# Cross layers of a four-layer attention program issued in half-batch blocks of two pairs of heads

**Profiler page.** One profiled execution on the slowest core, in us unless ns is written; L12 is line 12 of the kernel. 1 busy time (PEld: TensorE's weight loads), 2 busy tenths in 40 slices (PEclk: granted clock), 3 DMA queues, 4 the chain that ended last, 5 costly groups with the idle time before them and its releaser, 6 DMA issues.

```text
span 1431.3 us, 24249 instructions
## 1 busy us (share of the span) xinstructions
PE 1299.8 (91%) x8912; PEld 1016.8 (71%) x8912; DVE 826.7 (58%) x1900; ACT 741.6 (52%) x2037; POOL 542.9 (38%) x605
## 2 busy tenths in 40 slices
PE   6999999999879968999999779999997986786789
PEld 5777777777545546999999669999984655645637
DVE  4666666766559964666666636666664027728710
ACT  4655555555427855555555445555544245746640
POOL 3554545444349955222111222211102037538520
PEclk9999999999998997999999989999998998978989
DMA  6101010100010011111111001121001010000000
GB/s 245 47 25 49 25 49 25 49 25 27 3 60 0 2 61 45 38 38 46 63 42 38 8 30 45 38 68 38 9 1 59 0 59 1 1 16 1 1 0 30
DMA packets 15379, 50.41 MB, mean 35 GB/s; under 512 B 1824, under 2 KB 5152, under 8 KB 14240
## 3 DMA queue, kind: packets, MB, share of 16 engines
q1 hardware_dynamic: 15264, 48.87, 10.2%
HBM read 47.82 MB, written 1.05 MB: 34 GB/s over the span
## 4 chain that ended last, share of the span: by engine, by line
PE 80%; DVE 12%; ACT 3%; issue 2%; POOL 2%; DMA 0%; SPq 0%; DVEq 0%; POOLq 0%
PE pS L1610 13%; PE pT L1638 6%; PE acc L313 6%; PE acc L1689 6%; PE pC L376 5%; PE pT L363 4%; PE acc L1418 4%; PE pS L346 4%; PE pC L1674 4%; PE acc L332 4%; PE pS L1653 4%; DVE stats L1282 3%; PE acc L919 3%; PE acc L388 3%; PE heads_transposed L1125 2%
## 5 line engine op out<-in xcount | busy, mean ns | idle before, releaser
L1610 PE MATMUL pS<-split_sources,split_pair_weights 128*128 128x512 f32 x768 | 214.9, 416 | 15.2 <-POOL split_sources L1991 7.7
L663 POOL TENSOR_TENSOR probs<-probs,stats 128x512 f32<-128x512 f32 x128 | 130.4, 1040 | 182.1 <-DVE stats L541 182.1
L484 ACT ACTIVATE probs<-pS,stats 128x256 f32<-128x256 f32 x256 | 118.1, 473 | 135.8 <-DVE stats L536 135.8
L1610 PEld LDWEIGHTS pS<-split_sources,split_pair_weights 128*128 128x128 f32 x768 | 138.4, 193 | 42.4 <-POOL split_sources L1991 8.2
L1760 ACT ACTIVATE probsT<-pT 128x256 f32<-128x256 f32 x128 | 49.3, 385 | 199.7 <-PE pT L1664 199.7
L1927 POOL TENSOR_TENSOR split_pair_weights<-weights_a,split_pair_weights 128x1024 fp32r<-128x1024 f32 x16 | 35.1, 2192 | 280.1 <-ACT split_pair_weights L1769 280.0
L1689 PE MATMUL acc<-l_wo_parts,l_ctx_parts 128*128 128x256 f32 x768 | 122.9, 296 | 0.4 <-DVE l_ctx_parts L1865 0.4
L1638 PEld LDWEIGHTS pT<-l_wv_parts,split_sources 128*128 128x128 f32 x756 | 108.8, 192 | 17.1 <-ACT probsT L1760 5.7
L536 DVE TENSOR_REDUCE stats<-pS 128x2 f32<-128x512 f32 x128 | 82.4, 686 | 61.6 <-PE pS L346 61.5
L1638 PE MATMUL pT<-l_wv_parts,split_sources 128*128 128x256 f32 x756 | 113.1, 285 | 3.8 <-ACT probsT L1760 3.8
L313 PE MATMUL acc<-split_sources,split_pair_weights 128*128 128x512 f32 x372 | 102.1, 410 | 1.0 <-POOL split_pair_weights L650 0.7
(11 more groups left out here) (215 smaller groups left out, 2928.1 us busy)
## 6 DMA issues: line engine op xcount, KB each, us to landing
weights_a<-in_l_w SPq DMA_DIRECT2D x16, 771.0 KB, 4.3
weights_a<-in_l_w SPq DMA_DIRECT2D x16, 768.5 KB, 4.4
weights_b<-in_l_wo SPq DMA_DIRECT2D x16, 257.0 KB, 2.7
value_bias_rows<-in_l_bv SPq DMA_DIRECT2D x16, 256.0 KB, 4.5
w_fc<-in_l_w SPq DMA_DIRECT2D x4, 1024.0 KB, 6.0
bias_rows<-in_rows SPq DMA_DIRECT2D x1, 1536.0 KB, 13.3
x_residual<-in_x_dbl SPq DMA_DIRECT2D x2, 512.0 KB, 6.9
masked_scores<-in_ctx_dbl SPq DMA_DIRECT2D x2, 512.0 KB, 7.8
```

The source lines that it names most:

```text
L484: a = e.activation(self.E[:, n % 4, h, it, :], self.S[h][:, it, :], ACT.Exp, bias=self.st[:, 1, n % 4, h, it:it + 1], accum_out=self.st[:, ...
L663: e.tensor_tensor(self.E[:, n % 4, h, :, :], self.E[:, n % 4, h, :, :], self.st[:, 3, n % 4, h, :].unsqueeze(2).broadcast_to([P, 2, D]), A ...
L1610: mm = e.matmul(bank[:, :], self.w_qk[i % 2][kw][:, 1 - which, c, h * P:h * P + P], g.split[:, which, ks, c, half * HALF:half * HALF + HAL ...
```

**Old kernel.**

| | before |
|---|---|
| median of 3 runs | 1434.52 us |
| profiled execution | 1433.1 us |
| its span | 1431.3 us |
| TensorE busy | 1299.8 us (91%) |
| VectorE busy | 826.7 us (58%) |
| ScalarE busy | 741.6 us (52%) |
| GpSimd busy | 542.9 us (38%) |

**Computes.**

```python
def _cross_attention(q_in, kv_in, ...):                 # H = 16 heads of K = 128
    qh, kh, vh = (q_in @ wq + bq), (kv_in @ wk + bk), (kv_in @ wv + bv)   # split into heads
    kh = concatenate([kh, bias_k]); vh = concatenate([vh, bias_v])        # one learnt key and value
    weights = softmax(qh kh^T / sqrt(K))
    return (weights vh) @ wo + bo
x = x + _cross_attention(layer_norm(x), xf_1, ...)      # cross layer 1
x = x + _cross_attention(layer_norm(x), xf_2, ...)      # cross layer 2
x = x + gelu(layer_norm(x) @ w_fc1 + b_fc1) @ w_fc2 + b_fc2
```

**Modification.** The unit of work in the cross layers becomes a block: one pair of heads by half of the batches. The blocks go in the order pair 0 half 0, pair 1 half 0, pair 0 half 1, pair 1 half 1, then pairs 2 and 3, and so on, through both layers without the gap. A block's four projection groups are issued in the four steps ahead of its first unit, the first ten in an order of their own. The sums of batches 0 to 3 are complete eight units before those of batches 4 to 7, and the statistics, rows, transposes and copies of each two batches are issued inside the steps that follow; the same is done for the first normalisations, whose first half goes into the last six steps of layer 1's attention, and for the one ahead of the MLP, whose second half goes between the first products of the MLP. The first key projections are issued one in each of the last four steps of layer 1's attention; the first weights are rounded by ScalarE instead of GpSimd, at the start of that attention. Biases and learnt keys and values of all pairs come in one load. The MLPs compute the hidden values of four batches, their outputs, and then the other four; in the remaining normalisation stages two batches are transposed together. The other lines of the diff follow from this.

```diff
-        for b in range(B):
...
-            for c in range(KC):
-                src = g.hn[:, b % 4, c * P:c * P + P] if self.norm else g.x[:, b, c * P:c * P + P]
-                mm = e.transpose(self.banks[b % 2][:, c * P:c * P + P], src, g.ident)
-            mm.then_inc(self.t_full.sem, 1)
+        for c in range(GROUPS):
+            if c >= 2:
+                wait(e, self.done, 2 * c - 2)
+            self.transposes(e, c, self.banks[c % 2])
...
+        if self.cross:
+            self.cross.pool_first(e)
...
+        if self.cross:
+            for c in range(2):
+                self.n1.rstd_of(e, c)
+            for c in range(2):
+                self.cross.norms[0].rstd_of(e, c)
...
+            if self.cross and t >= self.R + 2:
+                self.cross.pe_key(e, t - self.R - 2)
...
+        if self.cross:
+            self.cross.act_first(e)
...
+            if self.cross:
+                first = self.cross.norms[0]
+                for c in range(2):
+                    if t == self.R:
+                        self.n1.statistics(e, c)
+                    if t == self.R + 1 + c:
+                        self.n1.finish(e, c)
+                        first.statistics(e, c)
+                    if t == self.R + 3 + c:
+                        first.normalise(e, c)
 
     def drained(self):
...
-        self.gT = g.big[:, :].rearrange("p (f t) -> p f t", f=8)
-        self.bO = [g.pS[0], g.pS[1], g.pT, g.pC]
+        self.gT = [g.big[:, 4096 * i:4096 * (i + 1)].rearrange("p (f t) -> p f t", f=8) for i in range(2)]
+        self.bF = [g.acc[0], g.acc[1], g.pS[0], g.pS[1]]
+        self.bO = [g.pT, g.pC]
...
-            for sem, value in (self.half_prev, self.prev)[half]:
-                wait(e, sem, value)
+            wait(e, self.norm.done, 4 * (half + 1))
...
                 if n >= 4:
                     wait(e, self.gelu, n - 3)
                 for c in range(KC):
-                    mm = e.matmul(g.acc[n % 4][:, :], g.w1[:, c, f * P:f * P + P],
+                    mm = e.matmul(self.bF[n % 4][:, :], g.w1[:, c, f * P:f * P + P],
                                   g.hT[:, c, half * HALF:half * HALF + HALF],
                                   start=c == 0, stop=c == KC - 1)
                 mm.then_inc(self.f_full.sem, 1)
-                n += 1
-        for b in range(B):
-            wait(e, self.gelu, 8 if b < 4 else 16)
-            if b >= 4:
-                wait(e, self.x, b - 3)
-            for f in range(8):
-                mm = e.matmul(self.bO[b % 4][:, 0:D], self.gT[:, f, b * P:b * P + P], g.w2[:, f, :],
-                              start=f == 0, stop=f == 7)
-            mm.then_inc(self.o_full.sem, 1)
+                if self.between and half == 0 and f in (1, 3):
+                    c = 2 + f // 2
+                    self.norm.transposes(e, c, g.acc[c])
+            if not self.between:
+                wait(e, self.norm.done, B)
+            for b in range(4 * half, 4 * half + 4):
+                wait(e, self.gelu, 8 * (half + 1))
+                if b >= 2:
+                    wait(e, self.x, b - 1)
+                for f in range(8):
+                    mm = e.matmul(self.bO[b % 2][:, 0:D], self.gT[half][:, f, b % 4 * P:b % 4 * P + P],
+                                  g.w2[:, f, :], start=f == 0, stop=f == 7)
+                mm.then_inc(self.o_full.sem, 1)
...
+            e.activation(self.gT[half][:, f, :], self.bF[n % 4][:, :], self.func,
+                         bias=self.b1[:, f:f + 1]).then_inc(self.gelu.sem, 1)
+            if self.between and n in (1, 3):
+                c = 2 + n // 2
+                self.norm.evacuate(e, c, g.acc[c])
...
-    N = PAIRS2 * B
-    HALF_N = N // 2
-    GAP = 3
-    ADD_STEP = [61, 63, 65, 67]
-    STAT_STEP = [61, 63, 65, 67]
-    NORM_STEP = [62, 64, 66, 68]
-    LN_STEP = [62, 64, 66, 68]
...
+    BLOCKS = 2 * PAIRS2
+    N = 4 * BLOCKS
+    STEPS = N + 3
...
+    FIRST_SCALE = [0, 2]
+    FIRST_STATS = [1, 3]
+    FIRST_ROWS = [3, 4]
+    ADD = [(57, 59, 65, 67), (121, 123, 129, 131)]
...
-        self.unit_at = {self.step(n): n for n in range(self.N)}
-        self.steps = range(self.step(self.N - 1) + 4)
-        self.groups_at = {}
-        for m in range(8, 8 * self.PAIRS2):
-            at = {68: 65, 69: 66, 70: 69, 71: 70}.get(m, m - 8 + (self.GAP if m >= 72 else 0))
-            self.groups_at.setdefault(at, []).append(m)
-        order = list(range(8)) + [m for t in self.steps for m in self.groups_at.get(t, [])]
+
+        self.groups_at = {0: [(1, 2)], 1: [(1, 3)], 2: [(2, 0)], 3: [(2, 1)], 4: [(3, 0)], 5: [(3, 1)],
+                          6: [(2, 2)], 7: [(2, 3)], 8: [(3, 2)], 9: [(3, 3)]}
+        for block in range(4, self.BLOCKS):
+            for j in range(4):
+                self.groups_at[4 * (block - 1) + j] = [(block, j)]
+        self.first_keys = [(0, 0), (0, 1), (1, 0), (1, 1)]
+        self.first_queries = [(0, 2), (0, 3)]
+        order = self.first_keys + self.first_queries
+        order += [m for t in range(self.N) for m in self.groups_at.get(t, [])]
...
+    @staticmethod
+    def block(k):
+
+        return 2 * (k // 4) + k % 2, k // 2 % 2
+
+    def unit(self, n):
+
+        i, half = self.block(n // 4)
+        return i, 4 * half + n % 4
...
+    def pe_key(self, e, n):
+        if n == 0:
+            for sem, value in self.split.drained():
+                wait(e, sem, value)
+            wait(e, self.a1.pt1, self.a1.R)
+        self.project(e, self.first_keys[n])
...
+            project_v(c)
+            first.transposes(e, c, g.acc[c])
+        for m in self.first_queries:
             self.project(e, m)
-        for t in self.steps:
-            if t in self.unit_at:
-                scores(self.unit_at[t])
-            if t - 1 in self.unit_at:
-                transposes(self.unit_at[t - 1])
+        for t in range(self.STEPS):
+            if t < self.N:
+                scores(t)
+            if 0 <= t - 1 < self.N:
+                transposes(t - 1)
             for m in self.groups_at.get(t, []):
                 self.project(e, m)
-            if t + 2 in self.unit_at and t + 2 >= 2:
-                project_v(self.unit_at[t + 2])
-            if t - 2 in self.unit_at:
-                context(self.unit_at[t - 2])
-            if t - 3 in self.unit_at:
-                output(self.unit_at[t - 3])
-            for c in range(4):
-                if t == self.LN_STEP[c]:
-                    rows_transposed(c)
+            if t + 2 < self.N:
+                project_v(t + 2)
+            if 0 <= t - 2 < self.N:
+                context(t - 2)
+            if 0 <= t - 3:
+                output(t - 3)
+            for c in range(2):
+                if t == self.FIRST_ROWS[c]:
+                    e.wait_ge(self.v_ready, 2)
+                    first.transposes(e, 2 + c, g.acc[2 + c])
+            for layer in range(2):
+                for c in range((4, 2)[layer]):
+                    if t == self.ADD[layer][c] + 1:
+                        self.norms[1 + layer].transposes(e, c, g.acc[c])
...
+        n1.statistics(e, 2)
+        n1.statistics(e, 3)
...
+            for c in range(2):
+                if t == self.FIRST_SCALE[c]:
+                    n1.finish(e, 2 + c)
+                if t == self.FIRST_STATS[c]:
+                    first.statistics(e, 2 + c)
+                if t == self.FIRST_ROWS[c]:
+                    first.normalise(e, 2 + c)
+            for layer in range(2):
+                for c in range(4):
+                    if t == self.ADD[layer][c]:
+                        self.norms[1 + layer].statistics(e, c)
+                    if t == self.ADD[layer][c] + 1:
+                        self.norms[1 + layer].normalise(e, c)
...
+        for c in range(2):
+            first.low(e, c)
+        n1.rstd_of(e, 2)
+        n1.rstd_of(e, 3)
...
+            for i in range(2, self.PAIRS2):
+                s = self.window(i)
+                if t == s + 1:
+                    self.low_qk(e, i)
+                if t == s + 2:
+                    self.low_v(e, i)
+                if t == s + 3:
+                    self.value_bias(e, i)
+                if t == s + 4:
+                    self.learnt_keys(e, i)
+                if t == s + 7:
+                    self.low_wo(e, i)
```

More of the change, by code:

```diff
@@ L763, in __init__, with statistics, rstd_of, normalise @@
         self.eps = 1e-5
+    def statistics(self, e, c):
+        row_stats(self, e, c)
+    def rstd_of(self, e, c):
+        row_rstd(self, e, c)
+    def normalise(self, e, c):
+        wait(e, self.rstd, c + 1)
+        if c >= 2:
+            wait(e, self.t_full, c - 1)
+        for b in (2 * c, 2 * c + 1):
+            e.tensor_scalar(self.g.hn[:, b % 4, :], self.g.x[:, b, :], self.mv[:, b, 0:1],
+                            self.rs[:, b:b + 1], ALU.subtract, ALU.mult).then_inc(self.h.sem, 1)
+    def transposes(self, e, c, bank):
+        wait(e, self.h, 2 * c + 2)
+        for b in (2 * c, 2 * c + 1):
```

(146 more changed lines are left out.)

513 lines of the change are left out of this document (186 added, 327 removed).

**Predicted.** TensorE was taken to bound the cross layers' steady steps, with time lost at three borders: 1434.5 - 22 - 13 - 9 + 5 = 1395.5 us. Predicted 1396 us, range 1384 to 1413.

**Outcome.** The edit saved 3.5% of the run time.

The changed kernel takes 1384.69 us (median of 4 runs, 1384.41 to 1384.97) against 1434.45 us: a ratio of 0.9652, 95% interval 0.9636 to 0.9669, or 49.8 us less. The prediction said 1396 us with a range of 1384 to 1413, so the time lies 0.7 us inside its lower end.

A forecast was written before the change was run, and what follows sets the result against it.

The forecast's parts named there:

- That TensorE sets the time and the change acts only where it runs dry: Steady cross-layer step: TensorE busy 204.00 of 204.00 us; this work is left alone, gains come at the cross stage's three borders.
- The border between the layers: 26 us lost, 22 won: Between the two cross layers: 56 us hold 30 us of work; half-batch blocks win back 22 of 26 us lost waiting.
- The border before: 13 us: Ahead of the cross layers: first steady projection group about 17 us earlier, less 2.9 us postponed groups and 1 us tail.
- The border behind: 9 us: Last output to first MLP product: 9.4 us, transposes keep about 1, fewer steps without projections give another 1.
- Against it: 5 us: Costs set against the border gains: two MLPs by halves, about 1 us each, and three norm stages, 1 us later each.
- the MLPs by halves: Each of two MLPs waits once more for a half's last gelu (0.69 us), so about 1 us lost each.
- the three norm stages that transpose two batches at a time: The three remaining norm stages, transposing two batches at a time, were guessed to end 1 us later each.
- The forecast of the slower side, 0.65 us more in each step: Alternating order makes 128 steps wait for a bank or weight half: 83 us lost, near 1478 us; chance of slower 0.07.

**Why the prediction was right, and which terms were off.**

The change makes the kernel 49.8 us faster (1434.45 to 1384.69 us, ratio 0.9652, 0.9636 to 0.9669). The main cause: at the borders of the two cross layers TensorE had waited for the normalisation of all eight batches, and the half-batch order gives it the other half's units meanwhile. In what follows a unit is one pair of heads by one batch, counted in order of issue from 0 to 127 over both cross layers. Between units 58 and 74, which hold the border between the layers, the same 467 TensorE instructions take 67.79 instead of 91.99 us, 15.7 us by less idle time and 8.5 us by a clock granted at 1.00 instead of 0.91. The steady step of 3.93 us is the same in both kernels. The prediction had this mechanism. Its time, 1396 us with a range of 1384 to 1413, held only just: the sum behind it, 1395.5 us, was 10.8 us too long.

*That TensorE sets the time and the change acts only where it runs dry* held. Its 8912 instructions are unchanged, the other engines are busy within 2.1 us of before, and the stretches won lie at borders and, by the transposes in pairs, in layer 3.

*The border between the layers: 26 us lost, 22 won.* It won 24.2 us. The steps that carry a normalisation grew as the prediction had it, by 4.9 us in sum. The prediction set down the lost time in one piece; two runs divide it. With the gap of three steps and the late normalisation put back alone, the kernel took 1397.19 us and this stretch 81.20 us, so they are 13.4 us. The other 10.8 us come, as the traces read, with the order of the units: the second half's queries had waited 4.4 us for their rounded rows, and in the new order the second pair's first half lies ahead of them. Transposing the rows in other banks, done alone in the kernel before, brought 2.9 us in all and 1.2 us in this stretch.

*The border before: 13 us, by moving keys and half of the norms into the attention's tail.* The forecast had the first projection group behind unit 0 about 17 us earlier, and it came 16.0 us earlier (541.23 instead of 557.20 us). From this it took 2.9 us for two projection groups left to later steps and 1 us for a longer tail. Four groups are put off, but to the last border, where they are paid; unit 13 starts 16.8 us earlier. The reason was in part the wrong one. With keys and first half put back behind the attention, the kernel took only 4.5 us more (1389.15 us). With all eight batches required ahead of the first queries as well, it took another 7.9 us (1397.01 us). Beginning with half of the batches is worth more than starting in the tail, and the prediction named half of the norms but counted the move, not the halving. By unit 13 the tail is worth 4.2 of the 16.8 us and the halving 7.1. Neither run has the other 5.5: of these, 3.5 lie between units 0 and 1, where the kernel before waited 2.3 us for weights that are now rounded earlier, and 1.3 in two steps without projections. That part is read from the traces.

*The border behind: 9 us.* With the normalisation put back between the last output product and the MLP, the kernel took 1393.9 us, 9.2 us more. From unit 120 to the MLP the trace shows 7.2 us won, since the four projection groups put off at the first border are done here. Before, the last eight units had no projections beside them and all but the last took 3.3 us, some 0.5 us of it idle; the put-off groups fill that and make four of these steps 0.7 us longer, or more where they carry a normalisation too. (The prediction read 9.4 us between the last output and the MLP; its rows give 9.5.)

*Against it: 5 us* was the step that failed. It had two terms, 2 us for the MLPs by halves and 3 us for the three norm stages that transpose two batches at a time. The second had the wrong sign. With single batches put back in these stages the kernel took 1390.21 us, 5.5 us more than with pairs. The stretch from layer 2's MLP to layer 3's took 217.50 us with them, against 212.63 in the changed kernel and 217.51 before, so 4.9 us were won and not 3 lost. Over all kernels run, the stretch took 215.5 to 217.5 us by single batches and 211.8 to 213.4 by pairs, 4.0 us apart by the means. As the traces read, the guess left out the hand-overs of a bank between TensorE and ScalarE: behind the first two banks there are two in a stage instead of six.

The MLPs by halves cost 4.4 us by the traces, not 2 (1.9 in layer 2, 2.6 in layer 3). Each waits for a gelu twice and not once, 0.78 us each time in layer 2, 0.87 and 0.82 us in layer 3, where before neither waited: 3.3 us. The rest is not the halves themselves. Layer 2's MLP holds eight transposes between its products (0.9 us, the 1 us that the prediction booked at the border behind), and the clock differs: granted at 1.00 instead of 0.98 over layer 2's MLP, while layer 3's first eight products took 4.68 us, against 3.60 for eight at full clock. The stretch of layer 3's MLP was 58.6 and 60.1 us in the two kernels with an undivided MLP and 60.9 to 62.3 us in the others, so its 2.6 us are sure to a microsecond or so at best.

So the step is off by 5.5 us (5 lost against 0.5 won), half of the 10.8 us by which the time fell below the sum; the rest is the first border (3.8 us more than forecast) and the middle one (2.2), less the last one (1.8 less than forecast), and 1.1 us by which the timed runs differ more than the profiled spans. No large errors cancelled, but nearly all went one way.

The forecast of the slower side, 0.65 us more in each step, did not occur: from unit 14 to unit 58 and from 75 to 120 the steps are 3.93 us in both. Only those with a normalisation inside are longer, by 0.4 to 0.8 us.

The runs are not a full account. What was put back cost 12.5 us at the middle border, 12.3 at the first (tail and halving together), 9.2 at the last and 5.5 in the norm stages, or 39.5 us if they simply add, which was not tried in one kernel. The order of the units in the middle border was not run alone, its 10.8 us are what one run left; the early rounding of the first weights was not put back either, and the 4.4 us of the MLPs are read from the traces.

The Trainium skill ("Perfetto Trace Analysis", Optimization Strategy) says that where a kernel has several regimes with different most-contended engines, interleaving them may help, besides improving each. The trace agrees at the middle border: in the kernel before, from 833 to 838 us, TensorE was busy 0.65 us and ScalarE 3.09, and the normalisation issued inside the steps of the other half's units, with the order of units that allows it, won 24.2 us over the border.

**What to carry to other kernels.**

Where a layer needs a reduction over all of its work before the next can begin, order the work so that half of the batches finish early, and give the engine that sets the time the other half's work meanwhile; at the first border that was worth 7.9 us, against 4.5 us for starting the same work a few steps ahead. Count the low clock behind a wait as part of the wait's price: in the middle border it was a third. When two engines hand a bank to and fro, count the hand-overs before the length of one: half as many banks, each with twice the work, made the three norm stages 3 us shorter in sum.

**What the hardware showed that was not expected.**

A wait's price went well beyond the wait. In the middle border 15.7 us less idle time came with 8.5 us less busy time for the same 467 instructions, at a granted clock of 1.00 instead of 0.91.

The clock also makes stretches differ whose code is the same, by more than the differences one wants to read there. The 32 first projection products of layer 3 took 16.20 us in the kernel with single batches put back in the norm stages, at a granted clock of 0.86, and 14.75 us in the kernel before, at 0.94, though both have a norm stage by single batches ahead of them:

```profile
1118.22 16.20 PE L939 MATMUL acc<-hT,weights_a 128*128 128x512 f32 x32
```

```profile
1164.17 14.75 PE L919 MATMUL acc<-hT,weights_a 128*128 128x512 f32 x32
```

Behind a norm stage by pairs they took 14.56 us in the changed kernel and up to 15.60 us in the others. So the 5.5 us that the pairs are worth by the timed runs hold about 3 us that the stages themselves show, and the rest is clock that falls and rises at other places, which one run does not tell from chance.
